# Scale columns on VectorE, the residual product ahead of the row, and a mixed copy in two halves: adaLN attention and mixture of experts on 8 cores

## The chip, the cores and the metric

One Trainium2 chip, 8 cores. All cores run the same program, each on its own 128 tokens. The metric is device microseconds of the slowest core for one execution.

## What is computed

A block of a diffusion transformer: two sequences of 512 tokens, width 256. A condition vector of each sequence gives six modulation vectors; attention with 16 heads of 128 and a mixture of 64 experts (8 for a token) follow, each on a modulated layer norm and each added back through a gate.

```python
mod = (silu(c) @ wmod).reshape(2, 6, 1, -1)
sa, ca, ga, sb, cb, gb = (mod[:, i] for i in range(6))     # shift, scale, gate, twice
ga, gb = clamped away from zero (size at least 0.25)
h = layernorm(x) * (1 + ca) + sa
x = x + ga * attention(h, Wqkv, Wout)
h = layernorm(x) * (1 + cb) + sb
x = x + gb * experts(h)       # top 8 of 64, softmax of their logits, silu(gate) * up, down
```

The modulation of the first layer norm matters here: the scale is 1 + silu(c) @ wmod[:, scale] and the shift is silu(c) @ wmod[:, shift]. Both are wanted as columns, one value for each of the 256 features, features on partitions (two chunks of 128).

## The kernel before

A core owns 128 query tokens and gets the other 384 tokens of its sequence as keys. The order on each engine is written out by hand; engines meet through semaphores, so an instruction starts when its engine has come to it and its waits are met.

**The start.** SP issues the loads in this order: own tokens, shift weights, two other token tiles (x_mid), the last one (x_last), then the first query weights in two halves, the first key weights, and so on. ScalarE issues the condition and the scale weights. Meanwhile TensorE warms up on zeros: three products of 512 columns and one of 128 (lines 1167 and 1169). It then transposes the own normalised tile (line 1173), makes for each chunk a shift column and a scale column (`column`, line 977: four products of 64 columns for each kind), and adds the own tokens to the output bank through the identity (`residual`, line 1161). An fp32 product shows as two records in the trace, a transpose as one.

ScalarE turns each column into `cols_a` (line 591 copies the shift, line 593 adds 1 to the scale) and uses both to make the modulated own tokens `h_own` (line 597). These are the moving operand of `first_query` (line 1015), whose two halves wait for the two halves of the query weights. Behind it come the transposes of the three other token tiles (line 1183), `query_key` of group 0 (line 1038), the gate row (line 993), the first scores, and the query product of group 1 (line 1005).

VectorE normalises the own tile (line 722), waits for the other tiles, takes their statistics (lines 709, 714, 717), gets the root from POOL (line 438) and normalises them; TensorE's transposes of line 1183 wait for that.

**Attention.** Four groups of four heads. For a group: scores, softmax, transposes of the probabilities, `mixing` (lines 1098 to 1105: probabilities times normalised tokens, two chunks c of 128 features into two banks), then the copy of the mixed chunks out of the banks with scale and shift, chunk 0 by VectorE (line 762), chunk 1 by ScalarE (line 536), and `value` (line 1121): for c = 0 four products of 128 columns, then for c = 1 four more, each chunk behind the copy of its own. After it come `query_key` of the group after next and the output product.

**Experts.** 16 groups of four experts follow, with TensorE working nearly without a gap (lines 1257 to 1290).

Of the kernel before, what the change touches and what calls it, by code (L numbers as in the profile page):

```python
# [7 lines left out]
ALU = mybir.AluOpType  # L8
# [6 lines left out]
P = 128  # L15
# [31 lines left out]
EARLY_HEADS, LATE_HEADS = ALL_HEADS[:3], ALL_HEADS[3:]  # L47
WARM_WIDE, WARM = 3, 1
COL = 64


def build_program():
# [7 lines left out]
    dram("cond_row", [1, DIM])  # L60
    dram("scale_a", [P, DC * DIM])
    wmod_in = dram("wmod", [MODS, P, DC * DIM])
# [7 lines left out]
    with ctx:  # L70
# [42 lines left out]
        rstd = sb(ctx, "rstd", [P, KT + 1])  # L113
        one_col = sb(ctx, "one_col", [P, 1])
        eps_col = sb(ctx, "eps_col", [P, 1])
# [28 lines left out]
        xn = sb(setup, "xn", [P, KT, DIM])  # L144
        wmod_scale_a = sb(setup, "wmod_scale_a", [P, 1, DC, DIM])
        wmod_shift_a = sb(setup, "wmod_shift_a", [P, 1, DC, DIM])
        wmod_gate_a = sb(setup, "wmod_gate_a", [P, DC, DIM])
        probe = sb(setup, "probe", [P, 2])
        setup.close()
        probs = [sb(attn, f"probs{i}", [P, GH, SEQ]) for i in range(2)]  # L150
# [50 lines left out]
        gate_bank, up_bank, ht_bank, down_bank, logit_bank = bank[0:2], bank[2:4], bank[4:6], bank[6], bank[7]  # L201
        shift_bank, scale_bank, gate_a_bank = (wide_bank[1], bank[2]), (head_bank, bank[3]), bank[3]
        first_query_bank = (head_bank, wide_bank[1])
# [12 lines left out]
        ident_zeroed, ident_ready, silu_c_done = sem("ident_zeroed"), sem("ident_ready"), sem("silu_c_done")  # L216
        shift_a_ready, scale_a_ready, cols_a_done = sem("shift_a_ready"), sem("scale_a_ready"), sem("cols_a_done")
        one_ready, eps_ready, std_done = sem("one_ready"), sem("eps_ready"), sem("std_done")
        cols_b_ready, cols_b_done = sem("cols_b_ready"), sem("cols_b_done")
# [10 lines left out]
        pt_ready, pt_hi_done, pt_lo_done = sem("pt_ready"), sem("pt_hi_done"), sem("pt_lo_done")  # L230
        mix_ready, mix_act_done, mix_dve_done = sem("mix_ready"), sem("mix_act_done"), sem("mix_dve_done")
        v_ready, o_hi_done, o_lo_done, o_done = sem("v_ready"), sem("o_hi_done"), sem("o_lo_done"), sem("o_done")
        wo_hi_done, wo_lo_done = sem("wo_hi_done"), sem("wo_lo_done")
# [169 lines left out]
        def _(pool):  # L403
# [51 lines left out]
            nc.gpsimd.memset(minus_half[:], -0.5).then_inc(half_ready, 1)  # L455
            nc.gpsimd.memset(one_col[:], 1.0).then_inc(one_ready, 1)
            nc.gpsimd.memset(eps_col[:], EPS).then_inc(eps_ready, 1)
# [39 lines left out]
        def _(act):  # L497
# [33 lines left out]
            def mix_copy(g):  # L531
                act.wait_ge(mix_ready, DC * g + 2)
                if g > 0:

                    act.wait_ge(v_ready, g)
                nc.scalar.activation(mix[:, 1, :], wide_bank[1][:], ACT.Identity, scale=cols_a[:, DC + 1, 0:1],
                                     bias=cols_a[:, 1, 0:1]).then_inc(mix_act_done, 1)

# [28 lines left out]
            def high_down(n):  # L567
                act.wait_ge(down_loaded[n], 16)
                if n >= EARLY:
# [5 lines left out]
            act.dma_start(cond[:], cond_in).then_inc(cond_loaded, 16)  # L575
            act.dma_start(wmod_scale_a[:].rearrange("p m c d -> p m (c d)"),
                          wmod_in[SCALE_A:SCALE_A + 1].rearrange("m p n -> p m n")).then_inc(wmod_scale_loaded, 16)

# [8 lines left out]

            act.wait_ge(one_ready, 1)
            for c in range(DC):
                act.wait_ge(shift_a_ready, c + 1)  # L590
                nc.scalar.activation(cols_a[:, c, :], shift_bank[c][:, 0:2], ACT.Copy).then_inc(cols_a_done, 1)
                act.wait_ge(scale_a_ready, c + 1)
                nc.scalar.activation(cols_a[:, DC + c, :], scale_bank[c][:, 0:2], ACT.Identity,
                                     bias=one_col[:, 0:1]).then_inc(cols_a_done, 1)
                act.wait_ge(xt_own_ready, c + 1)
                act.wait_ge(cols_a_done, 2 * (c + 1))
                nc.scalar.activation(h_own[:, c, :], bank[c][:, 0:P], ACT.Identity, scale=cols_a[:, DC + c, 0:1],
                                     bias=cols_a[:, c, 0:1]).then_inc(h_own_done, 1)
# [107 lines left out]
        def _(dve):  # L706
# [98 lines left out]

            normalise(0, 1, 1, own, own_norm)
            dve.wait_ge(x_mid_loaded, 16)
            token_stats(1, KT - 1, rest)
# [157 lines left out]
        def _(pe):  # L966
# [5 lines left out]

            def column(i, banks, w, loaded, ready):

                pe.wait_ge(loaded, 16)
                for c in range(DC):
                    last = nc.tensor.matmul(banks[i][:, 0:COL], w[:, 0, c, i * P:(i + 1) * P], silu_c[:, c, 0:COL],
                                            start=(c == 0), stop=(c == DC - 1))
                last.then_inc(ready, 1)

# [127 lines left out]
            def value(g):  # L1108
                pe.wait_ge(wvo_loaded[g % 2], 16 * (g // 2 + 1))
                if g < 2:  # L1110

                    pe.wait_ge(q_copied, g + 3)
                else:

                    pe.wait_ge(o_lo_done, g)
                for c in range(DC):
                    pe.wait_ge((mix_dve_done, mix_act_done)[c], g + 1)
                    for j in range(GH):
                        q = slice(j * P, (j + 1) * P)
# [66 lines left out]
            query_key(0)  # L1186
            pe.wait_ge(wmod_gate_loaded, 16)
            for c in range(DC):
# [176 lines left out]
```

## Time and profile before

| | us |
|---|---|
| median of 3 runs | 155.47 |
| lowest, highest | 155.44, 159.0 |
| the profiled execution | 156.09 |
| its span (first to last instruction), slowest core | 154.5 |
| spans of the 8 cores | 152.7 to 154.5 |

The profile shows one execution on one core unless a view names another; times in it count from the first instruction of that core. The profiled execution's own time lies around the span, so the two are not compared with each other. Engines: PE is TensorE's matmul (PEld its weight load), ACT ScalarE, DVE VectorE, POOL GpSimd, SP the engine that issues most transfers; a q behind a name is the engine's queue of such issues. L977 is line 977 of the kernel. In a timeline, what stands in brackets is how long the engine was idle before, and what ended it.

### The profile page before, as it was taken

What the parts mean: (1) busy time and instruction counts of PE and PEld (TensorE: products, weight loads), DVE (VectorE), ACT (ScalarE), POOL (GpSimd) and SP (SyncE); (2) the same over time, 40 slices, a digit from 0 to 9 for tenths busy, and PEclk for the clock granted to TensorE, in tenths of its full rate; (3) what the DMA queues carried; (4) which work ended last, traced back from release to release, by engine and by line L of the source; (5) the groups of instructions that cost most, each with busy time, mean ns of one, the idle gap of its engine ahead of it and who ended that gap; (6) DMA issues with size and microseconds to landing.
All of it is one profiled execution on the core that took longest, in us unless ns stands there. A gap on an engine that the chain in (4) does not pass through costs nothing.

```text
span 154.5 us, 3297 instructions; the slowest of 8 cores (152.7 to 154.5 us)
## 1 busy us (share of the span) xinstructions
PE 149.3 (97%) x949; PEld 135.3 (88%) x949; DVE 103.5 (67%) x228; ACT 99.0 (64%) x177; POOL 69.7 (45%) x54
## 2 busy tenths in 40 slices
PE   6988999999999999999999999999999999999993
PEld 3478898898898889988898898999999999999993
DVE  0263727792057720577249947599999999999963
ACT  3546555669385695756788255896888887747320
POOL 2120443489999599999999300094000000000040
DMA  3899999999997000599995006999999400000001
GB/s 50 193 297 333 328 327 328 319 317 333 336 334 287 15 6 0 153 305 305 308 322 208 0 0 164 262 295 297 343 338 359 199 4 0 0 0 4 0 2 34
DMA packets 8337, 29.77 MB, mean 193 GB/s; under 512 B 1024, under 2 KB 1664, under 8 KB 7808
## 3 DMA queue, kind: packets, MB, share of 16 engines
q1 hardware_dynamic: 8032, 29.30, 58.9%
q10 hardware_dynamic: 288, 0.26, 0.8%
q8 instruction: 8, 0.13, 0.4%
q14 instruction: 9, 0.07, 0.2%
HBM read 29.43 MB, written 0.13 MB: 191 GB/s over the span
## 4 chain that ended last, share of the span: by engine, by line
PE 91%; DMA 5%; SPq 1%; issue 0%; DVE 0%; DVEq 0%
PE bank L1257 7%; PE bank L1258 7%; PE bank L1266 7%; DMA wqk<-wqk 5%; PE bank L1098 5%; PE bank L1099 5%; PE bank L1105 5%; PE bank L1038 5%; PE bank L1079 5%; PE bank L971 5%; PE bank L969 5%; PE bank L970 4%; PE bank L1121 4%; PE bank L1005 3%; PE bank L1285 3%; PE bank L1286 3%
## 5 line engine op out<-in xcount | busy, mean ns | idle before, releaser
L727 DVE TENSOR_TENSOR gu_lo<-gu,we_hi 128x768 fp32r<-128x768 f32 x24 | 26.3, 1099 | 0.0
L565 ACT ACTIVATE we_hi<-gu 128x768 fp32r<-128x768 f32 x32 | 25.3, 846 | 0.0
L1257 PE MATMUL bank<-we_hi,h_hi 128*128 128x384 f32 x64 | 22.8, 356 | 0.0
L1258 PE MATMUL bank<-gu_lo,h_hi 128*128 128x384 f32 x64 | 21.6, 338 | 0.0
L494 POOL TENSOR_TENSOR down<-down,gates 128x768 f32<-128x768 f32 x1 | 1.8, 1835 | 41.3 <-DVE down_lo L732 41.3
L408 POOL TENSOR_TENSOR probs<-probs,row_inv 128x512 f32<-128x512 f32 x16 | 16.4, 1051 | 6.4 <-DVE row_inv L750 6.4
L520 ACT ACTIVATE probs<-bank,neg_max 128x512 f32<-128x512 f32 x16 | 11.0, 687 | 9.5 <-DVE neg_max L745 9.5
L1266 PE MATMUL bank<-we_hi,h_lo 128*128 128x384 f32 x64 | 16.4, 338 | 0.0
L912 DVE SCALAR_TENSOR_TENSOR hidden<-bank,routing,silu_g 128x96 f32<-128x96 f32 x64 | 15.6, 303 | 1.0 <-ACT silu_g L688 1.0
L754 DVE TENSOR_TENSOR pt_lo<-bank,pt_hi 128x512 fp32r<-128x512 f32 x16 | 10.8, 688 | 7.7 <-ACT pt_hi L528 7.5
L681 ACT ACTIVATE ht_hi<-bank 128x384 fp32r<-128x384 f32 x15 | 7.4, 493 | 12.8 <-PE bank L1277 12.8
L430 POOL TENSOR_TENSOR gu_lo<-gu,we_hi 128x768 fp32r<-128x768 f32 x8 | 14.6, 1860 | 0.0
L745 DVE TENSOR_REDUCE neg_max<-bank 128x1 f32<-128x512 f32 x16 | 11.0, 689 | 3.2 <-PE bank L971 2.8
L969 PE MATMUL bank<-keys_hi,qk_hi 128*128 128x512 f32 x30 | 13.0, 433 | 0.0
L1098 PE MATMUL bank<-pt_hi,xn_hi 128*128 128x512 f32 x32 | 12.8, 398 | 0.0
L572 ACT ACTIVATE down_hi<-down 128x768 fp32r<-128x768 f32 x15 | 12.6, 845 | 0.0
L1099 PE MATMUL bank<-pt_hi,xn_lo 128*128 128x512 f32 x32 | 12.5, 391 | 0.0
L528 ACT ACTIVATE pt_hi<-bank 128x512 fp32r<-128x512 f32 x16 | 9.2, 598 | 4.9 <-PE bank L1079 4.9
L1257 PEld LDWEIGHTS bank<-we_hi,h_hi 128*128 128x128 f32 x64 | 12.0, 188 | 0.4 <-issue 0.3
L1258 PEld LDWEIGHTS bank<-gu_lo,h_hi 128*128 128x128 f32 x64 | 12.1, 189 | 0.0
L971 PE MATMUL bank<-keys_hi,qk_lo 128*128 128x512 f32 x30 | 11.8, 394 | 0.0
L970 PE MATMUL bank<-keys_lo,qk_hi 128*128 128x512 f32 x30 | 11.7, 391 | 0.0
(153 smaller groups left out, 366.7 us busy)
## 6 DMA issues: line engine op xcount, KB each, us to landing
gu<-experts SPq DMA_DIRECT2D x16, 768.0 KB, 14.6
down<-experts SPq DMA_DIRECT2D x16, 384.0 KB, 14.8
wvo<-wvo SPq DMA_DIRECT2D x4, 1024.0 KB, 10.3
wqk<-wqk SPq DMA_DIRECT2D x7, 512.0 KB, 10.8
wmod_b<-wmod SPq DMA_DIRECT2D x1, 768.0 KB, 8.8
wqk<-wqk SPq DMA_DIRECT2D x2, 256.0 KB, 7.5
wmod_scale_a<-wmod ACTq DMA_DIRECT2D x1, 256.0 KB, 6.1
wmod_shift_a<-wmod SPq DMA_DIRECT2D x1, 256.0 KB, 5.9
```

The source lines that it names most:

```text
L408: nc.gpsimd.tensor_tensor(probs[g % 2][:, j, :], probs[g % 2][:, j, :], row_inv[:, col:col + 1].broadcast_to([P, SEQ]), ALU.mult).then_inc ...
L565: nc.scalar.activation(we_hi[n % EARLY][:, part, :], gu[n % PLACES][:, part, :], ACT.Copy).then_inc(we_hi_done[part], 1)
L727: nc.vector.tensor_tensor(gu_lo[n % PLACES][:, part, :], gu[n % PLACES][:, part, :], we_hi[n % EARLY][:, part, :].bitcast(F32), ALU.subtra ...
L912: nc.vector.scalar_tensor_tensor(out=hidden[n % 2][:, part], in0=up_bank[n % 2][:, part], scalar=routing[:, ex:ex + 1], in1=silu_g[n % 2][ ...
L969: nc.tensor.matmul(dst, hi, moving_hi, start=start, stop=False)
L970: nc.tensor.matmul(dst, hi, moving_lo, start=False, stop=False)
L971: return nc.tensor.matmul(dst, lo, moving_hi, start=False, stop=stop)
L1098: nc.tensor.matmul(wide_bank[c][:], xn_hi[:, k, d], hi, start=(k == 0), stop=False)
L1099: nc.tensor.matmul(wide_bank[c][:], xn_lo[:, k, d], hi, start=False, stop=False)
L1257: nc.tensor.matmul(bank_cols, h2_hi[:, c, :], we_hi[n % EARLY][:, part, cols], start=(c == 0), stop=False)
L1258: nc.tensor.matmul(bank_cols, h2_hi[:, c, :], gu_lo[n % PLACES][:, part, cols], start=False, stop=False)
L1266: last = nc.tensor.matmul(bank_cols, h2_lo[:, c, :], we_hi[n % EARLY][:, part, cols], start=False, stop=(c == DC - 1))
```

## The change

Five edits:

1. The 128-wide warm-up product is gone. `residual` takes its place.
2. Behind the residual TensorE makes one row, `condition_row`: silu(c) of all 256 features, the same on all partitions, in bank 3 (two products of 128 columns against the identity). The own transposes come behind it, then the shift columns alone.
3. VectorE makes the scale columns. For each chunk it multiplies the scale weights, laid out with the output features on partitions (the input `scale_a`, not used before), with the row, sums along the row into an accumulator, and adds 1. That stands between the normalisation of the own tile and the statistics of the other tiles.
4. ScalarE only copies the shift columns and waits for the scale columns of VectorE. The memset of a column of ones on POOL is gone.
5. In group 0 ScalarE copies mixed chunk 1 in two halves of 256 columns, and `value` waits for each half ahead of the two heads that read it.

On TensorE at the start of the program, before:

```order
L1167 MATMUL bank<-h_own 128x512 x3
L1169 MATMUL bank<-h_own 128x128
L1173 MATMUL bank<-ident,xn 128x128 x2
L977 MATMUL bank<-silu_c,wmod_shift_a 128x64 x2
L977 MATMUL bank<-silu_c,wmod_scale_a 128x64 x2
L977 MATMUL bank<-silu_c,wmod_shift_a 128x64 x2
L977 MATMUL bank<-silu_c,wmod_scale_a 128x64 x2
L1161 MATMUL bank<-x_own,ident 128x256
L1015 MATMUL bank<-h_own,wqk 128x128 x8
```

and now:

```order
L1184 MATMUL bank<-h_own 128x512 x3
L1178 MATMUL bank<-x_own,ident 128x256
L984 MATMUL bank<-ident,silu_c 128x128 x2
L1191 MATMUL bank<-ident,xn 128x128 x2
L989 MATMUL bank<-silu_c,wmod_shift_a 128x64 x4
L1027 MATMUL bank<-h_own,wqk 128x128 x8
```

The residual product moved ahead of the own transposes, the row came in behind it, and four of the eight column products are gone.

On VectorE at the same place, where `x_own` is the own tile and `x_rest` the other ones:

```order
 L717 TENSOR_SCALAR var_eps<-mean_var 128x1
 L722 TENSOR_SCALAR xn<-x_own,mean_var,rstd 128x256
+L810 SCALAR_TENSOR_TENSOR scale_terms,cols_a<-wmod_scale_a,bank 128x256
+L814 TENSOR_SCALAR cols_a<-cols_a 128x1
+L810 SCALAR_TENSOR_TENSOR scale_terms,cols_a<-wmod_scale_a,bank 128x256
+L814 TENSOR_SCALAR cols_a<-cols_a 128x1
 L709 BN_STATS bn<-x_rest 128x6 x2
 L714 BN_AGGR mean_var<-bn 128x2 x2
```

Four instructions stand ahead of the statistics of the other tiles, which stood right behind the own normalisation.

On TensorE at the value product of group 0, behind the last mixing product, before:

```order
L1121 MATMUL bank<-mix,wvo 128x128 [waits wvo_loaded0,q_copied,mix_dve_done]
L1121 MATMUL bank<-mix,wvo 128x128 x3
L1121 MATMUL bank<-mix,wvo 128x128 [waits mix_act_done]
L1121 MATMUL bank<-mix,wvo 128x128 x3
L1038 MATMUL bank<-q_t,wqk 128x128 [waits wk_loaded0,q_copied,mix_dve_done,mix_act_done]
```

and now:

```order
L1138 MATMUL bank<-mix,wvo 128x128 [waits wvo_loaded0,q_copied,mix_dve_done]
L1138 MATMUL bank<-mix,wvo 128x128 x3
L1138 MATMUL bank<-mix,wvo 128x128 [waits mix_half_done]
L1138 MATMUL bank<-mix,wvo 128x128
L1138 MATMUL bank<-mix,wvo 128x128 [waits mix_act_done]
L1138 MATMUL bank<-mix,wvo 128x128
L1050 MATMUL bank<-q_t,wqk 128x128 [waits wk_loaded0,q_copied,mix_dve_done,mix_act_done]
```

The wait for the whole copy moved two products back, and one for the first half stands where it was.

The diff, cut to its core:

```diff
@@ ScalarE @@
-                nc.scalar.activation(mix[:, 1, :], wide_bank[1][:], ACT.Identity, scale=cols_a[:, DC + 1, 0:1],
-                                     bias=cols_a[:, 1, 0:1]).then_inc(mix_act_done, 1)
+                halves = (slice(0, 2 * P), slice(2 * P, GH * P)) if g == 0 else (slice(0, GH * P),)
+                for cols in halves:
+                    done = mix_half_done if g == 0 and cols.start == 0 else mix_act_done
+                    nc.scalar.activation(mix[:, 1, cols], wide_bank[1][:, cols], ACT.Identity, scale=cols_a[:, DC + 1, 0:1],
+                                         bias=cols_a[:, 1, 0:1]).then_inc(done, 1)
...
-            act.dma_start(wmod_scale_a[:].rearrange("p m c d -> p m (c d)"),
-                          wmod_in[SCALE_A:SCALE_A + 1].rearrange("m p n -> p m n")).then_inc(wmod_scale_loaded, 16)
+            act.dma_start(wmod_scale_a[:].rearrange("p c d -> p (c d)"), scale_a_in).then_inc(wmod_scale_loaded, 16)
...
-            act.wait_ge(one_ready, 1)
             for c in range(DC):
                 act.wait_ge(shift_a_ready, c + 1)
-                nc.scalar.activation(cols_a[:, c, :], shift_bank[c][:, 0:2], ACT.Copy).then_inc(cols_a_done, 1)
-                act.wait_ge(scale_a_ready, c + 1)
-                nc.scalar.activation(cols_a[:, DC + c, :], scale_bank[c][:, 0:2], ACT.Identity,
-                                     bias=one_col[:, 0:1]).then_inc(cols_a_done, 1)
+                nc.scalar.activation(cols_a[:, c, :], shift_bank[c][:, 0:2], ACT.Copy).then_inc(shift_a_done, 1)
                 act.wait_ge(xt_own_ready, c + 1)
-                act.wait_ge(cols_a_done, 2 * (c + 1))
+                act.wait_ge(shift_a_done, c + 1)
+                act.wait_ge(scale_a_done, c + 1)
@@ VectorE, behind the normalisation of the own tile @@
+            dve.wait_ge(row_ready, 1)
+            dve.wait_ge(wmod_scale_loaded, 16)
+            for c in range(DC):
+                nc.vector.scalar_tensor_tensor(out=scale_terms[:, c, :], in0=wmod_scale_a[:, c, :], scalar=1.0,
+                                               in1=row_bank[:, 0:DIM], op0=ALU.mult, op1=ALU.mult,
+                                               accum_out=cols_a[:, DC + c, 1:2]).then_inc(scale_a_summed, 1)
+                dve.wait_ge(scale_a_summed, c + 1)
+                nc.vector.tensor_scalar(cols_a[:, DC + c, 0:1], cols_a[:, DC + c, 1:2], 1.0, None, ALU.add).then_inc(scale_a_done, 1)
             dve.wait_ge(x_mid_loaded, 16)
@@ TensorE @@
+            def condition_row():
+
+                for c in range(DC):
+                    last = nc.tensor.matmul(row_bank[:, c * P:(c + 1) * P], silu_c[:, c, :], ident[:], start=True, stop=True)
+                last.then_inc(row_ready, 1)
...
-                    pe.wait_ge((mix_dve_done, mix_act_done)[c], g + 1)
+                    if c == 1 and g == 0:
+                        pe.wait_ge(mix_half_done, 1)
+                    else:
+                        pe.wait_ge((mix_dve_done, mix_act_done)[c], g + 1)
                     for j in range(GH):
                         q = slice(j * P, (j + 1) * P)
+                        if c == 1 and g == 0 and j == GH // 2:
+                            pe.wait_ge(mix_act_done, 1)
...
-            for _ in range(WARM):
-                nc.tensor.matmul(bank[0][:, 0:P], h_own[:, 0, :], h_own[:, 0, :], start=True, stop=True)
             pe.wait_ge(ident_ready, 1)
+            residual()
+            pe.wait_ge(silu_c_done, 1)
+            condition_row()
             pe.wait_ge(xn_done, 1)
             for c in range(DC):
                 nc.tensor.transpose(bank[c][:, 0:P], xn[:, 0, c * P:(c + 1) * P], ident[:]).then_inc(xt_own_ready, 1)
-            pe.wait_ge(silu_c_done, 1)
+            pe.wait_ge(wmod_shift_loaded, 16)
             for i in range(DC):
-                column(i, shift_bank, wmod_shift_a, wmod_shift_loaded, shift_a_ready)
-                column(i, scale_bank, wmod_scale_a, wmod_scale_loaded, scale_a_ready)
-            residual()
+                shift_column(i)
```

## Rows read from the trace of the kernel before

**Rows 1.** The page: the chain that ended last; a DMA issue, us to landing

```profile
PE 91%; DMA 5%; SPq 1%; issue 0%; DVE 0%; DVEq 0%
...
wmod_scale_a<-wmod ACTq DMA_DIRECT2D x1, 256.0 KB, 6.1
```

**Rows 2.** Spans by core: from the first to the last instruction, granted clock

```profile
core 4: 152.9 us, clock 1.000
core 5: 154.5 us, clock 1.000
```

**Rows 3.** Chain that ended last, core 3, first 20 us: start us, us, what

```profile
3.37 8.48 DMA wqk<-wqk
...
12.09 1.13 PE bank L1015 x8
...
17.92 1.78 PE bank L1005 x16
```

**Rows 4.** Chain that ended last, core 5, first 20 us

```profile
2.90 7.59 DMA wqk<-wqk
```

**Rows 5.** Timeline, core 5: start us, us, engine, line, what

```profile
7.58 0.60 PE L977 MATMUL bank<-silu_c,wmod_shift_a 128*128 128x64 f32 x4
...
9.56 0.75 DVE L709 BATCH_NORM_STATS2 bn<-x_rest 128x6 f32<-128x256 f32 x2 [3.69 <-DMA x_rest<-x]
```

**Rows 6.** Chain that ended last, core 4, 6 to 18 us

```profile
7.39 1.73 PE bank L977 x16
...
16.33 1.67 PE bank L1005 x15
```

**Rows 7.** Timeline, core 4

```profile
7.33 0.75 DVE L709 BATCH_NORM_STATS2 bn<-x_rest 128x6 f32<-128x256 f32 x2 [1.53 <-DMA x_rest<-x]
```

**Rows 8.** Chain that ended last, core 7, first 20 us

```profile
8.95 0.76 DVE bn L709 x2
...
17.27 1.79 PE bank L1005 x16
```

**Rows 9.** Timeline, core 3, the start

```profile
1.47 5.46 PE L1167 MATMUL bank<-h_own 128*128 128x512 f32 x6 [1.47 <-DVE h_own L797]
...
6.72 0.55 PE L1169 MATMUL bank<-h_own 128*128 128x128 f32 x2
...
7.10 0.38 PE L1173 MATMUL bank<-ident,xn 128*128 128x128 f32 x2
...
8.72 0.76 DVE L709 BATCH_NORM_STATS2 bn<-x_rest 128x6 f32<-128x256 f32 x2 [2.71 <-DMA x_rest<-x]
...
9.06 0.46 ACT L597 ACTIVATE h_own<-bank,cols_a 128x128 f32<-128x128 f32 x1
```

**Rows 10.** Windows, core 3: busy us (x) by engine, PEclk, DMA share, GB/s

```profile
10.90:12.10 1.20, 0.01 (x1) 0.04 (x1) 1.01 (x4) 0.00 (x0) 0.74 (x2) 1.00 0.77 142
```

**Rows 11.** Timeline, core 3, VectorE: the nearest forms later in the kernel

```profile
30.76 0.43 DVE L793 SCALAR_TENSOR_TENSOR gates<-gate_sign,gate_size 128x256 f32<-128x256 f32 x1
...
97.84 0.22 DVE L893 SCALAR_TENSOR_TENSOR kept<-struck,expd 128x64 f32<-128x64 f32 x1 [0.26 <-ACT expd L672]
...
98.18 0.16 DVE L896 RECIPROCAL kept_inv<-kept_sum 128x1 f32<-128x1 f32 x1
```

**Rows 12.** Groups by form, core 3: xcount, busy us, mean ns, idle us

```profile
L738 DVE SCALAR_TENSOR_TENSOR qk_lo<-bank,cols_a,qk_hi 128x512 fp32r<-128x512 f32 x2 | 1.5, 746 | 0.0
```

**Rows 13.** Chain that ended last, core 3: value products of groups 0 and 1

```profile
40.20 0.89 PE bank L1121 x8
41.22 1.13 PE bank L1121 x8
42.34 1.79 PE bank L1038 x16
...
60.16 1.85 PE bank L1121 x16
```

**Rows 14.** Timeline, core 3, ScalarE: the mixed copy of group 0

```profile
40.29 0.78 ACT L536 ACTIVATE mix<-bank,cols_a 128x512 f32<-128x512 f32 x1 [1.03 <-PE bank L1105]
```

More of the change, by code:

```diff
@@ L47 @@
 EARLY_HEADS, LATE_HEADS = ALL_HEADS[:3], ALL_HEADS[3:]
-WARM_WIDE, WARM = 3, 1
+WARM_WIDE = 3
 COL = 64
@@ L60, in build_program @@
     dram("cond_row", [1, DIM])
-    dram("scale_a", [P, DC * DIM])
+    scale_a_in = dram("scale_a", [P, DC * DIM])
     wmod_in = dram("wmod", [MODS, P, DC * DIM])
@@ L113, in build_program @@
         rstd = sb(ctx, "rstd", [P, KT + 1])
-        one_col = sb(ctx, "one_col", [P, 1])
         eps_col = sb(ctx, "eps_col", [P, 1])
@@ L144, in build_program @@
         xn = sb(setup, "xn", [P, KT, DIM])
-        wmod_scale_a = sb(setup, "wmod_scale_a", [P, 1, DC, DIM])
+        wmod_scale_a = sb(setup, "wmod_scale_a", [P, DC, DIM])
         wmod_shift_a = sb(setup, "wmod_shift_a", [P, 1, DC, DIM])
@@ L148, in build_program @@
         probe = sb(setup, "probe", [P, 2])
+        scale_terms = sb(setup, "scale_terms", [P, DC, DIM])
         setup.close()
@@ L201, in build_program @@
         gate_bank, up_bank, ht_bank, down_bank, logit_bank = bank[0:2], bank[2:4], bank[4:6], bank[6], bank[7]
-        shift_bank, scale_bank, gate_a_bank = (wide_bank[1], bank[2]), (head_bank, bank[3]), bank[3]
+        row_bank, shift_bank, gate_a_bank = bank[3], (wide_bank[1], bank[2]), bank[3]
         first_query_bank = (head_bank, wide_bank[1])
@@ L216, in build_program @@
         ident_zeroed, ident_ready, silu_c_done = sem("ident_zeroed"), sem("ident_ready"), sem("silu_c_done")
-        shift_a_ready, scale_a_ready, cols_a_done = sem("shift_a_ready"), sem("scale_a_ready"), sem("cols_a_done")
-        one_ready, eps_ready, std_done = sem("one_ready"), sem("eps_ready"), sem("std_done")
+        row_ready, shift_a_ready, shift_a_done = sem("row_ready"), sem("shift_a_ready"), sem("shift_a_done")
+        scale_a_summed, scale_a_done = sem("scale_a_summed"), sem("scale_a_done")
+        eps_ready, std_done = sem("eps_ready"), sem("std_done")
         cols_b_ready, cols_b_done = sem("cols_b_ready"), sem("cols_b_done")
@@ L231, in build_program @@
         mix_ready, mix_act_done, mix_dve_done = sem("mix_ready"), sem("mix_act_done"), sem("mix_dve_done")
+        mix_half_done = sem("mix_half_done")
         v_ready, o_hi_done, o_lo_done, o_done = sem("v_ready"), sem("o_hi_done"), sem("o_lo_done"), sem("o_done")
@@ L455, in _ @@
             nc.gpsimd.memset(minus_half[:], -0.5).then_inc(half_ready, 1)
-            nc.gpsimd.memset(one_col[:], 1.0).then_inc(one_ready, 1)
             nc.gpsimd.memset(eps_col[:], EPS).then_inc(eps_ready, 1)
@@ L971, in three_pass, with shift_column @@
                 return nc.tensor.matmul(dst, lo, moving_hi, start=False, stop=stop)
-            def column(i, banks, w, loaded, ready):
-                pe.wait_ge(loaded, 16)
+            def condition_row():
                 for c in range(DC):
-                    last = nc.tensor.matmul(banks[i][:, 0:COL], w[:, 0, c, i * P:(i + 1) * P], silu_c[:, c, 0:COL],
+                    last = nc.tensor.matmul(row_bank[:, c * P:(c + 1) * P], silu_c[:, c, :], ident[:], start=True, stop=True)
+                last.then_inc(row_ready, 1)
+            def shift_column(i):
+                for c in range(DC):
+                    last = nc.tensor.matmul(shift_bank[i][:, 0:COL], wmod_shift_a[:, 0, c, i * P:(i + 1) * P], silu_c[:, c, 0:COL],
                                             start=(c == 0), stop=(c == DC - 1))
-                last.then_inc(ready, 1)
+                last.then_inc(shift_a_ready, 1)
             def columns(dst, w, mods, loaded, ready):
@@ L1186, in _ @@
             query_key(0)
+            pe.wait_ge(scale_a_done, DC)
             pe.wait_ge(wmod_gate_loaded, 16)
```

## The prediction

> **What bounds the kernel now.** First the page: TensorE holds 91% of the chain that ended last, transfers 5% [rows 1]. So only idle time or work of TensorE can be won, and the share of the transfers lies at the start. Next the spans by core: 154.5 us on cores 3 and 5, 152.9 on core 4 [rows 2]. The kernel takes as long as its slowest core, so one core is not enough. The chains of two cores give the key. On core 3 the tail behind the start of the second query product (line 1005) is 154.5 - 17.92 = 136.6 us, on core 4 it is 152.9 - 16.33 = 136.6 us, though that product began 1.6 us earlier there [rows 2, 3, 6]. From there on nothing hangs on absolute time, neither a transfer nor POOL: the spread of the cores is the spread of their first 18 us, and what TensorE gains later stays gained.
>
> Who ends those 18 us? On core 3 the second half of the first query weights: it lands at 3.37 + 8.48 = 11.85, its product starts at 12.09, and all that follows is TensorE [rows 3]. On core 5, as slow, the first half lands at 10.49 [rows 4]. On core 4 no transfer decides; TensorE runs through warm-up, transposes and the 16 column records of line 977 [rows 6]. On core 7 the tokens do it: the statistics of the other tiles start on VectorE at 8.95, and line 1005 at 17.27, 8.32 us later [rows 8]. So I use two rules: line 1005 starts no earlier than the weights allow, and no earlier than 8.32 us after VectorE's first L709 on the other tiles.
>
> **The warm-up and the columns on TensorE.** Removed: one 128-wide product (two records from 6.72, the next group at 7.10 on core 3 [rows 9]) and the eight scale-column records, half of 16 that took 1.73 us on core 4 [rows 6], so 0.9 us. Added: the row, two 128-wide products, four records, by the same row some 0.45 us. The residual moves from behind the columns to just behind the wide products. On core 3 TensorE then waits longer for the same two landings, so what it saves is worth nothing. Core 4 could gain, but is not the slowest. On the path of cores 3 and 5: 0.
>
> Does the clock suffer? From 10.90 to 12.10 core 3 has practically no TensorE work, and the granted clock stands at 1.00, the 2.4 GHz level [rows 10]. After the change the pause is longer: the first query half can start at most some tenths sooner than now, so the wait before 12.09 grows from 1.2 to about 1.5 us, and a second pause stands between the shift columns and that half. I take it that the clock holds, by the nearest row; beyond it nothing here shows, so it is a rival.
>
> **The block on VectorE.** New, between the own normalisation and the statistics of the other tiles: two scalar_tensor_tensor over 128x256 with an accumulator and two 128x1 additions, each addition behind a wait. Nearest rows: the form on 128x256 without accumulator took 0.43 us; a 64-wide one with accumulator 0.22, and the next instruction, which waits for it, starts 0.12 after its end (98.18 against 98.06); that one, over 128x1, took 0.16 [rows 11]. One column is 0.43 + 0.12 + 0.16 = 0.71, less some 0.05 where the next starts within its tail: 1.3 us for both. Bounds: at the 0.22 of the 64-wide one 2 x (0.22 + 0.12 + 0.16) = 1.0; at the 0.75 that the form takes over 512 columns 2 x (0.75 + 0.12 + 0.16) = 2.1 [rows 12]. I take 1.3, by the row of the same width.
>
> The form over two SBUF sources of 256 fp32 columns is among these rows at 0.43 us, and over 512 columns with one source in PSUM it takes 0.75, so width alone explains both [rows 11, 12]. The Trainium skill (Vector Engine (DVE) Microarchitecture Reference, section 7, Points that are easy to get wrong) says that scalar_tensor_tensor with two SBUF sources that are not bf16 runs at half the throughput, with no read port left for the accumulator. That speaks against the change, and would bring the block near its upper bound, which is rival A; by the rows it stays at 1.3, and no row here has the accumulator and the width together.
>
> When does the block start? It needs the scale weights and the row. The weights land 6.1 us after their issue at 1.5, at 7.6 [rows 1]. The row: TensorE is free at 6.72 on core 3; the residual's two records of 256 columns take 0.4 to 0.6 us there, since TensorE is just leaving the 1.2 GHz level (two 128-wide records hold 6.72 to 7.10 [rows 9]); four records and the drain add about 0.6. The row is ready near 7.9, and the block runs from 7.95 to 9.25. The statistics began at 8.72 [rows 9], so they slip by 0.5; 9.25 + 8.32 = 17.57, still ahead of the 17.92 that the weights set. The path hides it, with 0.35 us left. Core 5: its columns start only at 7.58, so the row comes near 8.2 and the block ends at 9.5; its statistics start at 9.56 [rows 5]. Hidden by 0.05. Core 4: block from 7.85 to 9.15 against statistics at 7.33 [rows 7]; 9.15 + 8.32 = 17.47, or 1.1 later than its 16.33, and its span goes from 152.9 to 154.0. Core 7: block to 9.1 against 8.95, +0.15. The fast cores lose up to 1.1 us and the slow ones nothing: the spread closes from below. On the slowest core: 0. At the upper bound the block ends 0.8 later: core 5 +0.75, core 3 +0.45. At the lower bound the fast cores lose 0.3 less and the slowest still nothing.
>
> On ScalarE two small scale copies go, the own h comes some tenths earlier and again meets the wait for the weights. POOL loses one small memset. No DMA is moved: the scale weights are the same 256 KB from the same queue.
>
> **The mixed copy in halves.** In the first group the 16 value records take 42.34 - 40.20 = 2.14 us, in the second 1.85. The middle shows why: eight records end at 41.09, and TensorE starts up again only at 41.22 [rows 13], when ScalarE's copy (40.29, 0.78 us, to 41.07) has reached it [rows 14]. The same form over 128 columns takes 0.46 (h_own) [rows 9], so over 256 it takes 0.46 + (0.78 - 0.46) / 3 = 0.57. First half to 40.86, and with the 0.15 that the present copy needs to reach TensorE 41.01: ahead of 41.09. The second half starts at 40.8 to 40.86, ends at 41.37 to 41.43, reaches TensorE at 41.52 to 41.58, and is wanted four records on, at 41.53. Gain: the whole 2.14 - 1.85 = 0.29 if both are hidden, 0.18 if the second is late by 0.05 and costs a restart, nothing if the halves cost so much more that the second comes as late as the whole did. I take 0.25. Behind that copy on ScalarE wait o_hi, which needs the whole value product anyway, and the next group's query_key, which needs it 16 records later. By the constant tail the gain reaches the end.
>
> **The sum.** The profiled execution took 156.09 us around a span of 154.5, so 1.6 lie outside: start 0, mixed copy -0.25, 155.85. It stood 0.62 above the median of the runs shown, 155.47. Against that median: **155.2 us**.
>
> **Rivals.**
> *A, slower: the new block makes VectorE the bound of the start on the slowest core.* For it: it stands in front of the token statistics, core 5 has 0.05 us to spare, and its start hangs on a row that TensorE makes while leaving its slow clock. Against: both slowest cores wait for weights that no VectorE work moves. It decides from a block end of 9.56 on core 5. At a block of 2.1 us: +0.75 - 0.25, 156.0 us.
> *B, the halves give nothing:* start 0, 155.5 us.
> *C, the clock falls in the thinner start.* For it: the longer pauses. Against: [rows 10]. Price: core 3's wide products ran at the 1.2 GHz level from 1.47 to 6.93, 5.46 us [rows 9]; if the level came back for 3 to 5.4 us of full work, half of that is lost, 1.5 to 2.7: about 157 us.
> *D, faster than forecast:* in other executions the weights may land earlier, and then the columns on TensorE are what slow cores wait for now. But the block then sets a floor of 9.25 + 8.32 + 136.6 - 0.25 = 153.9 for the span, so at most some tenths: 154.9 us.
> That the change does not do what it says has no weight beyond B: the order of instructions shows every part.
>
> **How the numbers follow.** Forecast 0.48 (154.95 to 155.4), B 0.17, A 0.20, C 0.05, D 0.10. The range takes A and D in and leaves C out: 154.7 to 156.1; in it are 0.3 us either way for the landings. 2% is 3.1 us, about what a measurement of this kernel can tell from no change; only a strong C comes near. Faster 0.01, same 0.97, slower 0.02.
>
> **What would show it.** Right: L810 at about 0.43 us, the block from 7.6 to 8.2 on, the first L709 on the other tiles at 9.0 to 9.6 on every core, the fast cores 0.3 to 1.1 us slower and the spread under 1 us; the slowest still chained to wqk; value records of the first group in about 1.85 us; a tail of 136.35 behind line 1005. Wrong: the chain of the slowest core through L810 and L709 (A); a pause within the second eight value records (B); 128-wide records over 0.2 us apart or a granted clock under 1 behind 12 us (C); a tail that is not 136.6 less the mixed gain.

## The result, and the profile after

The changed kernel took 156.72 us (median of 20 runs, 155.69 to 158.1), the kernel before 155.84 (20 runs, 155.42 to 176.2). The ratio is 1.0042, with a 95% interval of 1.0028 to 1.0056. So the change makes the kernel slower, by 0.42% or 0.65 us (the medians of all runs lie 0.9 us apart), where I forecast 0.25 us faster, and the median lies outside the range of 154.7 to 156.1. All ratios leave out slow executions, those in which a whole die was throttled or that took over 1.5% more than the fastest of their kernel, while counts of executions leave out only the former. The first chip of the experiments granted its cores less clock in stretches (on core 5 of the change 0.86 from 20 to 60 us, 1.00 from 60 to 80; means of 0.937 to 0.955 by core in that execution), so its times stand near 162 us.

The profiled execution of the change took 155.71 us, 1 us less than its median, and its spans look much as forecast:

```profile
core 0: 154.2 us, clock 1.000
core 1: 153.9 us, clock 1.000
core 2: 153.4 us, clock 1.000
core 3: 153.4 us, clock 1.000
core 4: 153.7 us, clock 1.000
...
core 7: 154.2 us, clock 0.999
```

The spans lay between 152.7 and 154.5 us before and lie between 153.4 and 154.2 now: fast cores lost (core 4: 0.8 us), the slowest did not. The page's chain (core 7, as slow as core 0), and the transfer of the scale weights, us to landing:

```profile
PE 94%; DVE 2%; issue 1%; POOL 0%; DVEq 0%; POOLq 0%
...
wmod_scale_a<-scale_a ACTq DMA_DIRECT2D x1, 256.0 KB, 4.3
```

The transfers' 5% of [rows 1] are gone from the chain of the slowest core, and VectorE has come in with 2%. The scale weights landed 4.3 us after their issue on core 7 (4.5 on core 0), not 6.1, so on these two cores the block waited for the row and not for them. Where VectorE stands, the chain of core 0 in its first 20 us says (start us, us, what):

```profile
1.47 5.46 PE bank L1184 x6
6.93 0.74 PE bank L1178 x2
7.67 0.46 PE bank L984 x4
...
8.29 0.44 DVE scale_terms L810 x2
...
8.83 0.15 DVE cols_a L814
8.98 0.34 DVE scale_terms L810 x2
...
9.42 0.06 DVE cols_a L814
...
9.53 0.77 DVE bn L709 x2
...
13.73 1.84 PE bank L1050 x16
...
17.84 1.23 PE bank L1017 x11
```

Read it from the top: wide products, residual, condition row (L984), then the new block on VectorE from 8.29 to 9.53, then the statistics of the other tiles at once, and 8.31 us behind them the second query product (L1017, line 1005 before). The weights of the first query, which ended the start of core 3 [rows 3], stand nowhere. The block is on the chains of cores 0, 2, 3, 5, 6 and 7; core 1 is chained to the load of the other tokens and core 4 to the query weights.

The value products of the first group and the copy in halves, core 0: the chain, and ScalarE's timeline.

```profile
40.13 1.95 PE bank L1138 x16
42.07 1.79 PE bank L1050 x16
...
59.87 1.85 PE bank L1138 x16
```
```profile
40.23 1.02 ACT L540 ACTIVATE mix<-bank,cols_a 128x256 f32<-128x256 f32 x2 [1.04 <-PE bank L1117]
```

What was 2.14 us in two pieces [rows 13] is one piece of 1.94 (40.13 to 42.07), against 1.85 in the second group: 0.20 of the 0.29 has gone. The tail behind L1017 is 154.2 - 17.84 = 136.4.

Nothing in this execution explains 156.72. What does is the mean granted clock of every core in every execution. I call a core low where its mean stands at 0.988 or 0.989 and the rest have 0.999 or 1.000 (on the first chip: where it stands 0.008 or more under the other core of its pair, 0 and 1, 2 and 3 and so on). By arithmetic 3.4 us at a granted clock of 0.50, which two traces below show, take 0.011 off a mean over 155 us. Of the 20 executions of the change 9 have no low core, and take 155.69 to 156.68, median 155.9. The other 11 have one or two, a low core is the slowest in each of them, and their median is 156.98. So the times fall in two heaps, and the profiled execution is one of the first. (Where the expectations below speak of 156.05 and of half of the executions, they rest on a first count of 10 for these 11.)

### The profile page after: what moved, and what is told of

It reads as the page before. It is cut to its first block, busy times and chain, and to the rows that moved or that the text cites. A ratio compares the mean times of both kernels' runs of the same rounds, so it can differ in the third digit from the quotient of the medians.

```text
span 154.2 us, 3291 instructions; the slowest of 8 cores (153.4 to 154.2 us)
## 1 busy us (share of the span) xinstructions
PE 148.8 (97%) x943; PEld 134.6 (87%) x943; DVE 104.4 (68%) x234; ACT 98.8 (64%) x176; POOL 69.7 (45%) x53
## 4 chain that ended last, share of the span: by engine, by line
PE 94%; DVE 2%; issue 1%; POOL 0%; DVEq 0%; POOLq 0%
PE bank L1274 7%; PE bank L1275 7%; PE bank L1283 7%; PE bank L1110 5%; PE bank L1111 5%; PE bank L1117 5%; PE bank L1050 5%; PE bank L1091 5%; PE bank L977 5%; PE bank L979 5%; PE bank L978 4%; PE bank L1138 4%; PE bank L1184 4%; PE bank L1017 3%; PE bank L1302 3%; PE bank L1303 3%
```

## The experiments

The theory (T): with less work for TensorE in the start, its granted clock falls to the 1.2 GHz level on some core in about half of the executions. Rivals: the block on VectorE (A of the prediction) costs all of it; the halves cost something; the fall comes from a later pause (T2).

**The change again.** The same kernel, once more.

> The change itself, to see its spread by core. Theory T (thin TensorE start): in about half of the executions one core shows a mean granted clock near 0.989, that is some 3.4 us at half clock within the span, and that core is the slowest at 155 to 155.7 us of span, 1 to 1.5 us above the 154.2 of undisturbed executions; times fall in two heaps, near 155.8 and near 156.9. Theory A (VectorE block on the path): no core below 0.998, one heap, spans of all cores within 153.4 to 154.6. In either case the kernel before has its cores at 1.000.

162.16 us, ratio 0.9998 [0.995, 1.0045]; low cores in 6 of 12 executions against 2 of 27 of the kernel before. The times are too rough on this chip, but the profiled execution holds what the first lacked. Core 5, the slowest: its windows (busy us and count by engine, PEclk, DMA share, GB/s), and TensorE's timeline.

```profile
7.50:11.40 3.90, 1.42 (x11) 1.12 (x10) 2.92 (x16) 1.09 (x4) 0.99 (x2) 1.00 0.97 318
...
11.46:11.87 0.41, 0.00 (x0) 0.03 (x1) 0.31 (x1) 0.00 (x0) 0.34 (x1) 0.50 0.98 380
...
11.50:14.80 3.30, 2.93 (x14) 2.96 (x15) 0.68 (x2) 0.77 (x2) 0.30 (x1) 0.50 1.06 366
14.90:17.00 2.10, 2.10 (x20) 2.08 (x19) 1.22 (x3) 1.71 (x4) 0.00 (x0) 1.00 1.04 328
```
```profile
6.78 1.00 PE L989 MATMUL bank<-silu_c,wmod_shift_a 128*128 128x64 f32 x8
9.71 1.13 PE L1027 MATMUL bank<-h_own,wqk 128*128 128x128 f32 x8 [1.93 <-DMA wqk<-wqk]
11.87 2.04 PE L1027 MATMUL bank<-h_own,wqk 128*128 128x128 f32 x8 [1.03 <-DMA wqk<-wqk]
13.71 1.39 PE L1199 MATMUL bank<-ident,xn 128*128 128x128 f32 x6
14.94 1.95 PE L1050 MATMUL bank<-q_t,wqk 128*128 128x128 f32 x16
```

Behind the shift columns TensorE waits 1.93 us for the first half of the query weights and 1.03 for the second. The granted clock falls to 0.50, the 1.2 GHz level, at 11.46, while TensorE still waits for the second half (from 11.46 to 11.87 it has no product), and stays there to 14.8. The second eight records of the first query take 2.04 us where the first eight took 1.13. That is rival C, seen.

**The halves alone**, in the kernel before, on the first chip and again on the second:

```diff
+halves = (slice(0, 2 * P), slice(2 * P, GH * P)) if g == 0 else (slice(0, GH * P),)
+for cols in halves:  # the copy of mix[:, 1] over cols, and in output_high its two waits
```

> The kernel before with the mixed copy of group 0 in halves, nothing else. Both theories: 0.25 us faster than before (0.18 to 0.29), ratio 0.9984, value products of group 0 in 1.85 us where they took 2.14, tail behind line 1005 of the old numbering 136.3 us where it was 136.6. Rival: the second half comes as late as the whole did, ratio 1.000.

161.45 us, ratio 0.9928 [0.9889, 0.9968], low cores in 0 of 8. The interval holds neither 1 nor the 0.9984 that was expected. The kernel before goes from 161.23 to 165.83 on this chip, and the second chip did not repeat the gain:

> The kernel before with the mixed copy in halves alone, once more, for its size. Both theories: 0.2 to 0.3 us faster than before, ratio 0.998 to 0.9987 if the chip holds its full clock, no core below its pair's clock. Rival (the halves give nothing): ratio 1.000.

155.72 us, ratio 0.9992 [0.9963, 1.0022], low cores in 1 of 12 against 4 of 33 of the kernel before. So the rival that the halves cost something finds no support. The 0.2 us that the trace shows does not come out of the times here: without low cores the medians are 155.69 and 155.72.

**The change without the block.** GpSimd sets the scale columns to 1, so the scale is left out of what is computed; the wait for the scale weights moves to a later place on ScalarE.

```diff
+for c in range(DC):
+    nc.gpsimd.memset(cols_a[:, DC + c, :], 1.0).then_inc(scale_a_done, 1)
...
-nc.vector.scalar_tensor_tensor(out=scale_terms[:, c, :], in0=wmod_scale_a[:, c, :], ...
...
-nc.vector.tensor_scalar(cols_a[:, DC + c, 0:1], cols_a[:, DC + c, 1:2], ...
```

> The change without VectorE's block (line 810 and 814); the scale columns are set to 1 by POOL, so the scale of the first norm is left out; TensorE's start is exactly as in the change. Theory T: the low-clock cores stay, in about half of the executions one core near 0.989 and 155 us; median 0.5 us or more above before. Theory A: first L709 on the other tiles is back at 0.1 us behind the landing of x, all undisturbed spans return to 152.7 to 154.3 us, median 0.2 to 0.5 us below before, no low clocks.

161.47 us, ratio 0.994 [0.9883, 0.9998], low cores in 0 of 10. For T that was a miss, and it gave rise to a new rival, K: the fall needs the block. So it ran again on the third chip:

> The change without the four VectorE instructions of the block; GpSimd sets the scale columns to 1 instead, so the scale is left out of the result. TensorE keeps the thin start of the change. Theory T (the pause of TensorE ahead of the first query lets the granted clock fall on some core in part of the executions): the pause is as long as in the change, so one or two cores at a mean granted clock near 0.989 in 3 to 8 of 12 executions, median 155.9 to 156.7, undisturbed executions near 155.5, some tenths under the change's 156.05, since the block's share (theory A) is gone. Rival K (the fall needs the block as well, since it lets all cores of the chip run in step, or because VectorE's work counts): no such core in 12, median 155.3 to 155.6, ratio 0.997 to 0.999. The same kernel had none in 10 on the first chip, which speaks for K.

156.69 us, ratio 1.0043 [1.0013, 1.0073]; low cores in 7 of 12 (9 cores) against 1 of 33 of the kernel before. K falls: without the block the loss is as large as in the change. Why the first chip showed none in 10 stays open. The 5 executions without a low core have a median of 155.40, the lowest of all kernels.

**A thicker start.** Each group of shift columns is computed twice, the copy into a bank that is overwritten.

```diff
+for c in range(DC):
+    nc.tensor.matmul(head_bank[:, 0:COL], wmod_shift_a[...], silu_c[:, c, 0:COL], ...)
```

> The change with four 64-column products put back behind each shift column, into an unused bank, so TensorE is as busy between 7 and 10 us as before; VectorE's block stays. Theory T: the low-clock cores vanish or get rare, one heap at 155.5 to 155.9, ratio to before 0.999 to 1.001. Theory A: no difference to the change, ratio near 1.004.

162.6 us, ratio 0.9976 [0.9931, 1.0022]; low cores in 2 of 11. T had expected none or few, and the change has 6 of 12 on this chip: fewer, but too few executions for a verdict. The products shorten the wait ahead of the query and do not close it: in the profiled executions it is 1.14 us at most here (core 1) and 1.93 in the change (core 5).

**One useless product, in two places of the change**: 512 columns wide ahead of the first query, or 256 wide behind it, ahead of the transposes of the other tiles.

```diff
 shift_column(i)
+nc.tensor.matmul(wide_bank[0][:], silu_c[:, 0, :], ..., start=True, stop=True)   # first kernel
 first_query()
+nc.tensor.matmul(wide_bank[0][:, 0:2 * P], silu_c[:, 0, :], ..., start=True, stop=True)   # second kernel
```

> The change with one 512-wide product of no use (0.85 us) between the shift columns and the first query product, where TensorE waits for the query weights. Theory T in the form that any pause in the start counts: executions in which one core falls 0.011 behind its pair's clock go from 6 in 12 to 0 to 2 in 12. Theory T2, that only the later pause counts (TensorE waits for the tiles that the VectorE block makes late): they stay at 4 or more in 12.

> The change with one 256-wide product of no use (0.43 us) between the first query product and the transposes of the other tiles, the pause that VectorE's block opens. Theory T2: executions with a low core go to 0 to 2 in 12. Theory T, any pause: they get fewer, 2 to 4 in 12, since the pause before the query stays. Theory A: no matter, the undisturbed spans stay as in the change.

Ahead of the query: 155.82 us, ratio 0.9999 [0.9978, 1.002], low cores in 0 of 10. Behind it: 156.99 us, ratio 1.0065 [1.0036, 1.0094], low cores in 7 of 12 (15 cores). On the same chip that is 0 of 10 against 7 of 12 (and 7 of 12 again with the short block below). Ahead of the query the product takes the loss back, within 0.2%; a product one place later, half as wide, does nothing for the clock that shows, where T itself had expected 2 to 4 of 12. T2 falls: it had expected 0 to 2, and without the block, which opens that later pause, there are 7 of 12 as well. A product as wide in the later place was not run. TensorE on core 2 with the product (L1195):

```profile
6.77 1.00 PE L989 MATMUL bank<-silu_c,wmod_shift_a 128*128 128x64 f32 x8
7.61 1.08 PE L1195 MATMUL bank<-silu_c 128*128 128x512 f32 x2
8.57 1.13 PE L1027 MATMUL bank<-h_own,wqk 128*128 128x128 f32 x8
```

**A short block**: VectorE's two products over 64 of the 256 columns, so the scale is summed over a quarter of its terms.

```diff
-nc.vector.scalar_tensor_tensor(out=scale_terms[:, c, :], in0=wmod_scale_a[:, c, :], ...
+nc.vector.scalar_tensor_tensor(out=scale_terms[:, c, 0:COL], in0=wmod_scale_a[:, c, 0:COL], ...
```

> The change with VectorE's two products over 64 columns in the place of 256, so three quarters of each sum are left out; the block falls from 1.24 to about 0.85 us. Theory A: undisturbed cores that start their statistics right behind the block end 0.4 us earlier, and the floor of the spans falls by 0.4. Theory T2: fewer low cores too, about half as many as in the change, since the pause on TensorE is 0.4 shorter. Theory T (thin TensorE alone): as many low cores as in the change.

156.36 us, ratio 1.002 [0.9989, 1.0051]; low cores in 7 of 12 (9 cores), but without low cores a median of 155.49. On the same chip the whole block has 155.75 and 156.1 without low cores (the two kernels above). VectorE on core 0 with the short block:

```profile
8.12 0.22 DVE L810 SCALAR_TENSOR_TENSOR scale_terms<-wmod_scale_a,bank 128x64 f32<-128x64 f32 x1 [2.34 <-DMA wmod_scale_a<-scale_a]
...
8.96 0.75 DVE L709 BATCH_NORM_STATS2 bn<-x_rest 128x6 f32<-128x256 f32 x2
```

The block takes 0.84 us in place of 1.24, and the median without low cores is 0.3 to 0.6 lower. That is 5 executions against 10 and 5 of kernels with one product more, so the size is rough: a block that is 0.4 shorter cannot give more than 0.4. The block is worth some tenths, and the clock falls as often without it.

**Which part thins the start.** Two kernels made of the one before. In the first TensorE no longer computes the scale columns (GpSimd sets them to 1, so the scale is left out), and with them go ScalarE's two copies of these columns, while ScalarE waits for the scale weights at a later place; VectorE, the warm-up product, the place of the residual and the mixed copy stand. In the second nothing but the order changes: the residual takes the place of the 128-wide warm-up product.

```diff
 # first kernel
-column(i, scale_bank, wmod_scale_a, wmod_scale_loaded, scale_a_ready)
 # second kernel
-for _ in range(WARM):
-    nc.tensor.matmul(bank[0][:, 0:P], h_own[:, 0, :], h_own[:, 0, :], start=True, stop=True)
 pe.wait_ge(ident_ready, 1)
+residual()
...
-residual()
 first_query()
```

> The kernel before with one thing changed: TensorE does not compute the scale columns (eight records less); GpSimd sets them to 1, so the scale is left out. Warm-up product, place of the residual, whole mixed copy and VectorE stay as before. If T holds for the thinning alone: a pause of 0.8 us or more ahead of the first query on most cores, low cores in 2 to 6 of 12 executions; undisturbed executions at 155.5 to 155.8, since the slowest core waits for weights. If it needs the residual's move too: at most one low core, ratio 0.997 to 1.001.

> The kernel before with one thing changed: the residual's two products stand in the place of the 128-wide warm-up product, and nothing fills their old place ahead of the first query. Complete result. T: TensorE gets to the wait ahead of the first query some 0.4 us earlier and finds the same landing, so the pause grows by 0.4 us, to a shorter one than in the change: low cores in 1 to 4 of 12 executions, median 155.6 to 156.1. Rival: the kernel before has low cores in 4 of 35 as it is, and this adds nothing: 0 to 2 of 12, ratio 0.999 to 1.001.

Without the scale columns: 156.5 us, ratio 1.0032 [1.0003, 1.0062]; low cores in 5 of 11 (8 cores). With the early residual: 155.74 us, ratio 1.0026 [0.9998, 1.0054]; low cores in 3 of 12. The kernel before has 1 of 33 on this chip. Taking out the eight records (and ScalarE's two copies) is enough, without the rest of the change; the moved product may do it too (3 of 12 is too few to be sure). The second kernel's profiled execution caught a fall at full clock elsewhere. Its spans, then the windows of core 6 and TensorE's timeline there:

```profile
core 1: 154.1 us, clock 0.999
...
core 6: 155.9 us, clock 0.989
core 7: 153.0 us, clock 1.000
```
```profile
7.00:11.00 4.00, 2.99 (x21) 2.39 (x20) 1.11 (x6) 1.07 (x5) 0.00 (x0) 1.00 0.94 331
11.00:14.40 3.40, 3.40 (x16) 3.40 (x17) 1.92 (x7) 0.98 (x3) 1.40 (x2) 0.50 0.90 308
14.40:17.00 2.60, 2.60 (x25) 2.60 (x24) 1.06 (x2) 2.08 (x4) 0.00 (x0) 1.00 1.01 345
```
```profile
8.81 0.63 PE L977 MATMUL bank<-silu_c,wmod_shift_a 128*128 128x64 f32 x4 [0.85 <-DMA wmod_shift_a<-wmod]
...
10.94 3.65 PE L1015 MATMUL bank<-h_own,wqk 128*128 128x128 f32 x16 [0.16 <-ACT h_own L597]
```

This is the price of one fall: the first query at the 1.2 GHz level, 3.65 us for 16 records that took 2.02 on core 0 of the change, so 1.6 us, and the span is 1.8 us over that of core 1, the next slowest. Note also that TensorE waited 0.85 us ahead of the shift columns and only 0.16 ahead of the query. So this fall is not tied to the pause ahead of the query, which T had come to name.

**The halves with a product in the kernel before**, as the version that should keep the gain without the loss:

```diff
+halves = (slice(0, 2 * P), slice(2 * P, GH * P)) if g == 0 else (slice(0, GH * P),)
...
 residual()
+nc.tensor.matmul(wide_bank[0][:, 0:2 * P], silu_c[:, 0, :], ..., start=True, stop=True)
 first_query()
```

> The kernel before with the second mixed chunk of the first group copied in halves, and one useless product over 256 columns between the residual and the first query. Complete result. T: TensorE's pause ahead of the first query shrinks by 0.1 to 0.2 us where there is one and no core falls to 0.989: 0 or 1 of 12 executions; time by the tail 0.2 to 0.3 us under the kernel before, ratio 0.997 to 0.999, unless the product itself delays the first query on cores where nothing is waited for, which costs those cores 0.1 us and not the slowest. Rival: filling does nothing for the clock (low cores 1 to 3 of 12, as the kernel before), ratio 0.998 to 1.000.

155.67 us (155.31 to 156.02), ratio 1.0007 [0.9996, 1.0018]; low cores in 0 of 12. The scatter is the smallest of all kernels, but the median is that of the kernel before (155.68 on this chip). The expected 0.1 to 0.3% did not come, and with 1 of 33 for the kernel before, 0 of 12 says nothing on the clock.

Executions with a low core, by kernel, on the chips at full clock:

```
kernel                               chip    executions  with a low core  median without / with
the kernel before                    2       33          4                155.72 / 157.75
the kernel before                    3       33          1                155.66 / 158.5
the change                           its own 20          11               155.90 / 156.98
residual early                       3       12          3                155.68 / 157.22
no scale columns on TensorE          3       11          5                155.73 / 157.54
the change without block             3       12          7                155.40 / 156.84
the change, short block              2       12          7                155.49 / 156.81
the change, product behind query     2       12          7                156.10 / 157.23
halves alone                         2       12          1                155.69 / 157.32
the change, product ahead of query   2       10          0                155.75 / -
halves and product in before         3       12          0                155.68 / -
```

## Why the prediction was wrong, point by point

**The step that failed** is the one on the clock: "I take it that the clock holds, by the nearest row". The row was one window of one core in one execution, 1.2 us of idle time at a granted clock of 1.00 [rows 10]. It showed that one such pause need not bring the clock down. It said nothing on how often one does, and the clock falls in the kernel before too, in 5 of 66 executions on two chips. The change raised that to 11 of 20. Rival C, with a chance of 0.05, was the true case in these. Its price was 1.5 to 2.7 us, its time about 157. One fall costs 1.6 us of the first query; between the medians with and without a low core lie 1.1 in the change (156.98 - 155.9), 1.1 to 1.8 in the kernels made of it or of the kernel before, and 2.0 in the kernel before itself (4 executions on the second chip). Why the difference is smaller in the change is not shown; a core that falls need not be one that was slow, and that may be a part. So mechanism and size were in the prediction, and the chance was not.

**"Waits longer for the same two landings, so what it saves is worth nothing."** True of the time saved, and that was where I stopped. The work taken out of the start was what kept the clock up in most executions. Adding and taking away show it: in the kernel before, eight records less bring low cores from 1 of 33 to 5 of 11 on one chip; in the change, one product put in ahead of the query brings 0 of 10, against 11 of 20 in the change and 7 of 12 on the same chip with the product behind the query. What is shown is how often the clock falls; that the falls lie in the start rests on the two traces that caught one.

**The block.** Forecast 1.3 us from rows of 0.43, 0.12 and 0.16 [rows 11]; measured 1.24 (8.29 to 9.53). Its start was forecast at 7.6 to 8.2; on core 0 it was 8.29, since the two records of the residual took 0.74 us there (6.93 to 7.67) and not 0.4 to 0.6. The statistics of the other tiles were forecast at 9.0 to 9.6 on every core and stand at 8.76 (core 2) to 9.53 (core 0); 9.53 + 8.32 = 17.85 against 17.84. The timeline of VectorE on core 0:

```profile
8.29 0.42 DVE L810 SCALAR_TENSOR_TENSOR scale_terms<-wmod_scale_a,bank 128x256 f32<-128x256 f32 x1 [2.50 <-PE bank L984]
8.64 0.08 DVE L810 DVE_READ_ACCUMULATOR scale_terms<-wmod_scale_a,bank 128x1 f32 x1
8.83 0.15 DVE L814 TENSOR_SCALAR cols_a<-cols_a 128x1 f32<-128x1 f32 x1
8.90 0.41 DVE L810 SCALAR_TENSOR_TENSOR scale_terms<-wmod_scale_a,bank 128x256 f32<-128x256 f32 x1
```

The accumulator is read by an instruction of its own, 0.08 us, and the product takes no longer for it than the 0.43 of the form without. The halved throughput that the Trainium skill (Vector Engine (DVE) Microarchitecture Reference, section 7, Points that are easy to get wrong) gives for two SBUF sources that are not bf16 is not seen in the 0.42 us of this product, and need not be: one of its two sources is the row in PSUM. So it was no argument against the change, as the prediction had it.

**"On the slowest core: 0", the slowest still chained to wqk.** This step failed too. In the profiled execution the slowest span fell by 0.3 us, as forecast, but that is luck: the chain goes through L810 and L709, which was A's sign, and the 154.5 before was a high one. Over the executions without a low core the slowest span has a median of 154.1 in the kernel before and 154.3 in the change. The block sets the start of the core, and does so without being longer than forecast. I had priced A only for a block of 2.1 us and read the slack of two cores in one execution (0.05 and 0.35 us). The landings move: in the profiled change the block, and not a landing, ended the start of six of the eight cores. Its cost is some tenths: the change without it has 155.40 where the change has 155.90 (5 and 9 executions, on two chips), and a block 0.4 us shorter has 155.49 against 155.75 and 156.1. The floor of 153.9 that D named is about where the spans stand (153.4 to 154.2), though cores 2 to 5 stand below it.

**The mixed copy.** Forecast 0.25, measured 0.20 in the trace: the half copies took 0.56 to 0.57 as forecast (two in 1.02 us, overlapping), and 0.1 us is left: the records start 0.11 us apart, and the ninth at 40.94, 0.19 behind the eighth, which is 0.15 behind the end of the first half copy (40.23 + 0.56). The tail was forecast at 136.35 behind line 1005 and is 136.4. In the times no gain can be told: ratios of 0.9992 and 1.0007 with intervals that hold 1, and one of 0.9928 on the rough first chip.

**The sum.** Of the 1.5 us between the forecast of 155.2 and 156.72, 0.37 is the base: the three runs shown had a median of 155.47, all 20 of that kernel 155.84. In executions without a fall the change stands at 155.9, 0.2 above the 155.72 and 155.66 of the kernel before on two other chips: the block's tenths less the halves'. That split rests on the trace, the short block and the kernel without a block, and was not measured in one kernel. The rest of the executions stands 1.1 above that, and the median of all, 156.72, is the edge of that heap. I had also written that a measurement of this kernel can tell about 2% from no change; it told 0.42%, with an interval of 0.14% either way.

**What stays open.** In which execution, and on which core, the clock falls. The length of one wait does not tell. Core 4 of the profiled change waited 2.08 us in one piece, more than either core that fell did at a time (core 5 above had a second wait of 1.03), and kept 1.000:

```profile
6.98 1.00 PE L989 MATMUL bank<-silu_c,wmod_shift_a 128*128 128x64 f32 x8
10.06 2.12 PE L1027 MATMUL bank<-h_own,wqk 128*128 128x128 f32 x15 [2.08 <-DMA wqk<-wqk]
```

Open too is why the change without the block had no low core in 10 executions on the first chip and had them in 7 of 12 on the third, and whether ScalarE's two copies have a part in the kernel without scale columns.

## What to carry to other kernels

Work that TensorE does while it would else wait for a transfer cost nothing that can be told here (a useless product in the kernel before: ratio 1.0007), and may be what holds its clock: before it is taken out, price the fall (here 1.6 us of the first query) and give it a real chance, and afterwards try one useless product in the hole. Read the mean granted clock of every core in every execution, not only the profiled one: the profile here was of the lucky half, 1 us under the median. And with eight cores to wait for, an edit that uses up the slack of the slowest core in one profile can cost some tenths over many executions, because the landings that gave the slack move.

## What the hardware showed that I had not expected

On core 6 of the kernel with the early residual the granted clock fell to 0.50 at 11.0 us, when the core was at work again: TensorE was busy from 10.94 on and for 2.99 of the 4 us before, and the fast level came back at 14.4. On core 5 of the change it fell at 11.46, within a wait. The Trainium skill (TensorE: Matmul & The Clock Gate, A second HAM failure mode: psum-queue depth-cycling) tells of a kernel whose clock goes back and forth between its two levels because TensorE idles briefly and often between groups of products. The two falls here are single ones and follow waits for transfers; they agree with it in that no long idle stretch was needed: the waits were 0.85 us in one and 1.93 and 1.03 in the other, with work between. One product ahead of the query, 1.08 us in its row, took the executions with a fall to 0 of 10, where the one placed behind the query left them at 7 of 12.
